# Attention followed by mixture of experts: another order of the last four attention steps and of the tail

**Profiler page.** How to read it: one execution, slowest core, us unless ns; L and a number is a source line. 1 busy time by engine, 2 the same in 40 slices (tenths; PEclk the granted TensorE clock), 3 DMA queues, 4 the chain that set the end, 5 groups by cost and what they waited for, 6 DMA issues and landing times.

```text
span 323.5 us, 7469 instructions
## 1 busy us (share of the span) xinstructions
PE 281.4 (87%) x2798; PEld 235.4 (73%) x2798; DVE 234.1 (72%) x654; ACT 228.3 (71%) x430; POOL 97.0 (30%) x136
## 2 busy tenths in 40 slices
PE   7789899999999999989999999987787209999970
PEld 6568678888888878868777887766566209999970
DVE  0869976677879896877988787775736614899981
ACT  3499877888888787878878779874354205988860
POOL 5022211311134221152523115224033310355453
PEclk9999999999999999999999999998978557999995
DMA  6669999940000000000000000000000034566610
GB/s 201 193 174 354 296 267 272 274 97 0 2 2 2 0 2 3 1 19 10 8 2 2 1 2 27 0 11 2 0 18 19 17 129 151 172 204 203 207 38 1
DMA packets 31719, 27.37 MB, mean 85 GB/s; under 512 B 1771, under 2 KB 25270, under 8 KB 31684
## 3 DMA queue, kind: packets, MB, share of 16 engines
q1 hardware_dynamic: 30306, 24.72, 27.7%
q0 software_dynamic: 1248, 2.14, 2.0%
q10 hardware_dynamic: 130, 0.04, 0.1%
HBM read 9.46 MB, written 11.78 MB: 66 GB/s over the span
## 4 chain that ended last, share of the span: by engine, by line
PE 52%; DVE 18%; ACT 12%; issue 7%; POOL 5%; DMA 3%; SPq 2%; POOLq 0%; DVEq 0%; ACTq 0%
PE ps_scores L1227 6%; DVE p_lo L650 6%; PE ps_scores L1020 5%; PE ps_work L967 4%; ACT p_hi L475 4%; PE ps_work L962 4%; PE ps_work L968 3%; PE ps_scores L1014 3%; PE ps_work L969 3%; PE ps_scores L1238 3%; ACT probs L468 3%; PE ps_proj L1238 3%; PE ps_ctx L1049 2%; DMA slots<-pay,slot_i 2%; PE ps_ctx L1051 2%
## 5 line engine op out<-in xcount | busy, mean ns | idle before, releaser
L405 POOL TENSOR_SCALAR_AFFINE_SELECT probs<-probs 128x512 f32<-128x512 f32 x64 | 44.4, 716 | 113.8 <-ACT probs L468 113.7
L650 DVE TENSOR_TENSOR p_lo<-probs,p_hi 128x1024 f16<-128x1024 f32 x64 | 58.7, 959 | 9.8 <-ACT p_hi L475 9.7
L468 ACT ACTIVATE probs<-ps_scores,log_factor 128x1024 f32<-128x1024 f32 x64 | 54.2, 900 | 14.4 <-PE ps_scores L1014 14.3
L475 ACT CAST p_hi<-probs 128x1024 f16<-128x1024 f32 x64 | 50.2, 837 | 5.8 <-POOL probs L405 5.8
L1020 PE MATMUL ps_scores<-w2T 64*128 64x256 f32 x256 | 50.2, 389 | 0.0
L1049 PEld LDWEIGHTS ps_ctx<-v_hi,p_hi 128*128 128x128 f16 x384 | 34.9, 98 | 14.5 <-DVE p_lo L650 7.0
L1014 PEld LDWEIGHTS ps_scores<-w2T 64*128 64x128 f32 x256 | 35.5, 186 | 13.2 <-issue 11.7
L1049 PE MATMUL ps_ctx<-v_hi,p_hi 128*128 128x65 f16 x384 | 38.9, 196 | 5.1 <-DVE p_lo L650 4.0
L453 ACT ACTIVATE w2T<-ps_work,small 128x512 f32<-128x512 f32 x64 | 40.8, 696 | 2.9 <-PE ps_work L969 2.8
L1014 PE MATMUL ps_scores<-w2T 64*128 64x128 f32 x256 | 42.0, 284 | 0.0
L573 ACT ACTIVATE w2n<-ps_scores,w1n 128x128 f32<-128x128 f32 x92 | 26.3, 368 | 22.3 <-PE ps_scores L1227 21.9
(11 more groups left out here) (179 smaller groups left out, 660.1 us busy)
## 6 DMA issues: line engine op xcount, KB each, us to landing
slots<-fill SPq DMA_DIRECT2D x4, 2244.0 KB, 21.4
w1n<-wb SPq DMA_DIRECT2D x23, 259.0 KB
w2n<-in_L_ffn_w_dram SPq DMA_DIRECT2D x1, 2048.0 KB, 15.1
w2n<-slots SPq DMA_DIRECT2D x23, 66.0 KB, 2.0
x_all<-in_L_attn_states_dram SPq DMA_DIRECT2D x1, 768.0 KB, 9.1
wb<-in_L_attn_Wq_dram SPq DMA_DIRECT2D x2, 256.0 KB, 4.4
wb<-in_L_attn_Wk_dram SPq DMA_DIRECT2D x2, 256.0 KB, 4.7
wb<-in_L_attn_Wv_dram SPq DMA_DIRECT2D x2, 256.0 KB, 5.1
```

Source lines behind the costliest of these rows:

```text
L405: pool.affine_select(out=v, in_=v, compare_op=ALU.is_ge, fill=0.0, base=0, pattern=[[0, 4], [1, P]], channel_multiplier=-1).then_inc(probs ...
L468: act.activation(probs[:, g % 2, cols], ps[:, cols], ACT.Exp, scale=DH ** -0.5, bias=log_factor[:]).then_inc(exp_done, 1)
L475: act.copy(p_hi[:, g % 2, cols], probs[:, g % 2, cols]).then_inc(p_hi_ready, 1)
L650: dve.tensor_tensor(p_lo[:, g % 2, cols], probs[:, g % 2, cols], p_hi[:, g % 2, cols], ALU.subtract).then_inc(probs_ready, 1)
```

**Timings so far.**

- time, median of 3 (lowest, highest): 326.24 us (326.11, 328.62)
- the profiled execution's own time: 325.65 us
- its span: 323.5 us
- busy share of the span: TensorE 87%, VectorE 72%, ScalarE 71%, GpSimd 30%
- busy in 220 to 226 us (steps 30 and 31): TensorE 4.02 us, VectorE 2.85, ScalarE 3.16, GpSimd 2.23
- busy in 235.5 to 241 us (tail): TensorE 4.25 us, VectorE 2.23, ScalarE 3.73, GpSimd 1.63
- granted clock of TensorE, 213 to 220 / 220 to 226 / 235.5 to 241 / 248 to 254 us: 1.00 / 0.81 / 0.69 / 0.50

**Computes.**

```python
def attn(x):                       # x: (8, 256, 128)
    q, k, v = (heads(tanh(x @ W + b)) for W, b in ((Wq, bq), (Wk, bk), (Wv, bv)))
    alpha = softmax(where(causal, q @ k.T / sqrt(64), min))
    return tanh(merge(alpha @ v) @ Wo + bo)

x = layernorm(x + attn(x))
aff = x @ centroids.T              # 8 experts
assign = argmax(aff)
a = sigmoid(aff[assign])
h = relu(layernorm_e(x) @ w1[e].T + b1[e])   # e = assign
y = a * (x + h @ w2[e].T + b2[e]) + (1 - a) * x
out = layernorm(x + y)
```

**Modification.** Only the order of work inside each engine's program changes, and bank_plan with it. In steps 28 to 31 ScalarE rounds the probabilities (high_probs) before it rounds the transposed contexts (high_ctx), and VectorE subtracts them (low_probs) before low_ctx. In the tail TensorE computes the last contexts before an output projection, and the third block's affinities and ranks come later: the affinities behind the last transposed contexts, the ranks behind the last output projection and two more groups of turned weights. ScalarE and VectorE split the last contexts before the third block's routing (exp_gate; take_aff, choose, take_ranks), and ScalarE takes the tanh of the last block's output after two instead of five drained groups of weights.

```diff
--- before.py
+++ after.py
@@ -47,7 +47,7 @@
         if k >= 2:
             plan.append(("ctxT", k - 2))
         plan += [("v", m) for m in value_units(k) if m < groups]
-    return plan + [("ctxT", groups - 2), ("aff", last - 1), ("rank", last - 1), ("ctxT", groups - 1), ("attn", last),
+    return plan + [("ctxT", groups - 2), ("ctxT", groups - 1), ("aff", last - 1), ("rank", last - 1), ("attn", last),
                    ("x1T", last), ("aff", last), ("rank", last), ("count", 0)]
 
 
@@ -275,6 +275,7 @@
         stored = [sem(f"stored{n}") for n in range(LOADS)]
 
         GROUPS = 8 * BLOCKS
+        FEW_V = GROUPS - 4
         plan = bank_plan(GROUPS)
         slots_of = slot_plan(BLOCKS)
         slots_before = [sum(len(v) for at, v in slots_of.items() if at < k) for k in range(GROUPS + 1)]
@@ -533,9 +534,12 @@
                 if k == 1:
                     act.wait_ge(wout_loaded, 16)
                     act.copy(w_hi[3][:], stage[:, 3 * HD:4 * HD]).then_inc(wout_hi_ready, 1)
+                if k >= FEW_V:
+                    high_probs(k)
                 if k >= 2:
                     high_ctx(k - 2)
-                high_probs(k)
+                if k < FEW_V:
+                    high_probs(k)
                 if s >= 2 and i == 1:
                     exp_gate(s - 2)
                 for m in value_units(k):
@@ -545,8 +549,8 @@
                     high_weights(0, 1)
                     high_weights(1, 1)
             high_ctx(GROUPS - 2)
+            high_ctx(GROUPS - 1)
             exp_gate(BLOCKS - 2)
-            high_ctx(GROUPS - 1)
 
             wbv = wb[:].rearrange("p (e c) -> p e c", e=E)
 
@@ -556,10 +560,10 @@
                 dst = wbv[:, n, 0:F] if n < E else w2T[:, (n - E) * F:(n - E + 1) * F]
                 act.copy(dst, ps_scores[:, n % 3, :]).then_inc(turn_drained, 1)
 
-            for n in range(5):
+            for n in range(2):
                 drain_turned(n)
             tanh_out(BLOCKS - 1)
-            for n in range(5, 11):
+            for n in range(2, 11):
                 drain_turned(n)
             copy_x1T(BLOCKS - 1)
             for n in range(11, 16):
@@ -821,10 +825,12 @@
                 if k >= 1:
                     normalise(k - 1)
                     drain_beside(k)
-                if k >= 2:
+                if 2 <= k < FEW_V:
                     low_ctx(k - 2)
                 low_probs(k, 0)
                 low_probs(k, 1)
+                if k >= FEW_V:
+                    low_ctx(k - 2)
                 for m in value_units(k):
                     if m < GROUPS:
                         split_v(m)
@@ -843,11 +849,11 @@
                 if s >= 2 and i == 1:
                     place(s - 2)
             normalise(GROUPS - 1)
+            low_ctx(GROUPS - 2)
+            low_ctx(GROUPS - 1)
             take_aff(BLOCKS - 2)
             choose(BLOCKS - 2)
-            low_ctx(GROUPS - 2)
             take_ranks(BLOCKS - 2)
-            low_ctx(GROUPS - 1)
             place(BLOCKS - 2)
 
             wbv = wb[:].rearrange("p (e c) -> p e c", e=E)
@@ -1182,18 +1188,18 @@
                 last.then_inc(turned, 1)
 
             turn_ctx(GROUPS - 2)
+            contexts(GROUPS - 1)
             project_out(GROUPS - 3)
-            contexts(GROUPS - 1)
-            last_affinities(BLOCKS - 2)
             pe.wait_ge(wffn_loaded, 48)
             for n in range(0, 3):
                 turn_weights(n)
             project_out(GROUPS - 2)
-            last_ranks(BLOCKS - 2)
             turn_ctx(GROUPS - 1)
+            last_affinities(BLOCKS - 2)
+            project_out(GROUPS - 1)
             for n in range(3, 5):
                 turn_weights(n)
-            project_out(GROUPS - 1)
+            last_ranks(BLOCKS - 2)
             turn_weights(5)
             turn_attn(BLOCKS - 1)
             for n in range(6, 12):
```

**After the run.** Run time went up by 0.93%.

The kernel became slower: 329.7 us against 327.3 us on the same chip (medians of nine runs each). Ratios here are of the means, 330.2 us to 327.1 us: 1.0093, 95% interval 1.0057 to 1.0129, which is +3.0 us (+1.9 to +4.2). Timed once more on another chip the ratio was 1.010 (1.0053 to 1.0147). Medians, means and ratios are of fast runs alone, which leaves out one run of the kernel before and two of the one with the new order in steps 29 to 31 alone, all over 1.5% above the fastest run of the same kernel. The profiled execution took 329.41 us, its span was 327.2 us.

What follows compares the result with a forecast made beforehand. No engine is full; a loop of waits between engines sets the pace. The 1.15 us won are spent and 0.9 added, 327.1 us; 0.2 off for the clock gives 326.9 us, range 324.8 to 328.6.

Steps and rivals of the forecast that it cites:

- the routing sets the end: Tail, third block's routing: pushed back behind the last contexts, so place starts at 238.2 against 237.31 us, 0.9 later.
- the last block's own path: Tail, last block's rstd at 245.27 us, level with the landing at 245.23: some 3 us earlier, alone worth nothing.
- the landing: Third block's scatters arriving at 245.23 us, 7.9 us after place starts; everything after hangs on it, unchanged.
- the last step: Last attention step: p_lo directly after the x1T copy, at 226.9 us, 1.15 us earlier.
- in the steps ahead of that I count no gain: Attention steps before the last: p_hi waits for GpSimd's mask, or an older block's scatters hold VectorE; no gain.
- the clock: Last rows, TensorE: 0.2 us off for room upward; full clock brings back some 2.2 us, to about 324.9 us.

**Why the prediction was wrong.**

The forecast was 326.9 us, 0.7 us above the kernel before; measured were +3.0 us. **The kernel became slower mainly because the third block's routing was pushed back by 1.5 to 2.0 us behind the last contexts, and the last block's LayerNorm waits for the scatters of that routing: this the forecast had. The gain of 1.2 to 1.7 us in the last steps, which should have paid for most of it, was eaten by a delay of 1.9 to 2.3 us at step 28: this the forecast had put at nothing, and it is why the forecast missed.**

Eight profiles are compared here: one of the kernel before, two of the whole change and five of kernels with a part of it. Each is a single execution.

- **Right: the routing sets the end.** Forecast was that place of the third block (where VectorE works out the slots for its scatters) would come 2.05 us later behind the last contexts, that the last block's own path, some 3 us earlier, would bring nothing, and that the rest hangs on the landing. Measured: 6.08 us from the last normalisation of contexts to place became 8.08 us in one profile and 7.57 us in the second, and VectorE stood 4.5 us at the last LayerNorm for the scatter. The input of the last block's inverse root did come 3.1 us earlier, counted from place, but the root stands behind the scatters on GpSimd's queue. That 2.00 us so nearly meets the 2.05 is in part luck: 1.49 us come from the order, and the other 0.5 us in the first profile from a granted clock of 0.69 instead of 1.00 while eight turned weights ran. With only the routing put back in its old place the stretch was 6.08 us again and the kernel took 328.75 us, against 330.78 us for the whole change on the same chip; the two intervals overlap and the means are only 1.3 us apart, so the size rests on the profiles. With the new order in the tail alone the kernel took 330.92 us, ratio 1.0102, clear of the spread.
- **Right in kind, nearly in size: the last step.** Forecast was 1.15 us for p_lo (the low parts of the probabilities) following the x1T copy directly. Measured from the normalisation in step 31 to the start of p_lo: 2.42 us before, 1.51 after, so 0.91 us. Another 0.8 us, not in the forecast, came from the contexts of step 30: from the start of that step's p_lo to the normalisation behind them 4.22 us before and 3.43 after, with TensorE's granted clock at 0.78 and 1.00 in the stretch. All six profiles with the new order there had 3.42 or 3.43 us at 0.99 or 1.00, both with the old one 4.1 to 4.2 us at 0.78 or 0.79; order and clock are not told apart.
- **Missed: the condition of that gain.** The forecast did not see that it needs both parts. With the new order in the steps and the old tail the kernel took 330.13 us, ratio 1.0085, and the stretch to the last normalisation was 18.7 us against 18.4 before, since the projection ahead of the last contexts waited 2.35 us for cT_lo. In the whole change the condition is met, so this does not enter its error.
- **Wrong, the step that failed: "in the steps ahead of that I count no gain".** It also counted no loss. In step 28 the new order starts p_lo on VectorE 0.17 us ahead of GpSimd's inverse root, where cT_lo (the low parts of the transposed contexts) had been. The root took 1.95 us instead of 1.04, and behind it on GpSimd's queue stands the scatter for which LayerNorm of the third block waits. These 0.91 us are shown to hang on the order: 1.94 or 1.95 us in four profiles of four with the new order in step 28, 1.04 us in four of four with the old one, that of the otherwise whole change among them. The Trainium skill, "SBUF — State Buffer", section "Who interferes with whom", says that a VectorE instruction with two SBUF inputs contends with a GpSimd instruction that reads SBUF. The trace agrees where p_lo is first: p_lo reads two tensors from SBUF and ended at 210.40 us, the root ended 0.90 us behind it, and cT_lo, which reads PSUM and SBUF, left it at 1.04 us. Where the root is first the trace shows no such loss: before, p_lo began 0.43 us behind the start of the root, overlapped it for 0.6 us, and both kept their lengths.
- **The other 1.0 to 1.4 us of the delay at step 28 is a consequence of it.** The scatter behind the root landed 3.6 to 4.1 us after its issue in the four profiles with the new order in step 28, and 2.6 to 2.7 us in three of the four with the old one, but 4.7 us in the fourth. A packet of 16 KB on the DMA queue named instruction, which by its name loads code, starts 3.4 to 3.7 us after the start of the root in all eight. Behind a root of 1.04 us the scatter's packets go out at 3.1 to 3.5 us, just ahead of it; behind one of 1.95 us they go out at 3.8 us, and one of them starts only as the code packet ends (within 0.02 us in all four), 0.6 to 1.0 us behind the rest. That the two share a DMA engine is inferred from these times. In the one late case with a short root the code packet came at 3.4 us and caught the last packets of the scatter. Over the whole set the picture is the same: of 128 scatters (16 in each profile) 14 landed 3.1 us or more after their issue, and each of these had packets still to start when such a code packet was on its way. The old order misses the code packet by a hair in three profiles of four, the new one meets it in four of four.
- **In time this is less clear than in the profiles.** With step 28 alone put back in its old order both parts of the delay were gone from the profile, but the time was 329.87 us, ratio 1.007, only 0.8 to 1.0 us below the whole change and not clear of the spread. What holds the other runs of that kernel back is open.
- **Wrong in sign: the clock.** 0.2 us were taken off because the clock had room upward. From the last LayerNorm to the tile table all four profiles with the new tail took 12.6 us, those with the old routing 11.6 to 12.1. In the four with the new tail TensorE had stood idle for 5.0 to 5.5 us when that LayerNorm was done, and the four transposes behind it took 1.11 or 1.12 us at half clock (granted 0.50). In the four with the old routing it had been idle for 1.8 to 3.4 us, and they took 0.66 or 0.67 us (granted 1.00 before, 0.92 with the routing put back). The longer wait thus cost another 0.45 us.

The sum of the whole change by the first profile: +1.9 at step 28, -1.7 in the steps, +2.0 in front of place, +0.2 in the scatters, +0.45 behind the last LayerNorm, +2.8 us; in the second profile +3.1 us. The forecast had nothing at step 28, -1.15 in the steps, +2.05 in front of place and -0.2 for the clock, +0.7 us.

**What to carry to other kernels.**

When two paths meet at one wait, level with each other, shortening one and lengthening the other can only lose: here 3 us of head start for the last block bought nothing, and the routing pushed back by 1.5 to 2.0 us went through to the end. Before reordering an engine that is off the critical path, list what runs on the neighbouring engine at that moment: moving a VectorE operation with two SBUF operands onto GpSimd's short operation made that one 0.9 us longer, and the transfer behind it then ran into a code load that it had just missed before. And test the halves of a reordering separately: here neither half was faster alone, and the gain of the one needed the other, because the order on one engine was its condition on another.

**What was not expected of the hardware.**

- GpSimd's inverse root of 128x4 values takes 1.04 us, and 1.94 to 1.95 us when a VectorE subtraction with both operands in SBUF (1.22 us) started 0.17 us ahead of it. When the same subtraction started 0.43 us behind it, both kept their lengths.
- The landing of one and the same indirect scatter varied from 2.6 to 4.7 us after its issue between profiles, while most of the sixteen in each profile took 2.3 to 2.7 us. All 14 that took 3.1 us or more, of 128, met a code packet of 16 KB, which itself took 0.9 to 1.6 us.
- Executions of the kernel before varied from 324.5 to 329.2 us in one set of 21 runs, more than the effects studied; the position of the same instruction in step 25 differed by 2.1 us between profiles although all code ahead of it was the same.
